# Conditioning products of the first norm on four sequences, and the modulation's products and loads in another order

### What does this kernel compute?

```python
# layer 1: AdaLN, attention with 16 small heads
scale, shift = split(emb @ W_emb + b_emb)          # one row per sequence
xn = rms_norm(x, g_norm) * (1.0 + scale) + shift
q, k, v = split(xn @ W_qkv); q, k = rms_norm(q), rms_norm(k)
o = softmax(q k / 4) v;  h = o + o @ W_out
# layer 2: causal attention with biases, and a residual
x = x + attn2(h)
# layer 3: adaLN-Zero block
shift1, scale1, gate1, shift2, scale2, gate2 = split(cond @ ada_w + ada_b, 6)
x1 = ln(x) * (1.0 + scale1) + shift1
x3 = x + gate1 * (attention16x128(x1) @ out_w + out_b)
x2 = ln(x3) * (1.0 + scale2) + shift2
x3 = x3 + gate2 * (gelu(x2 @ ffn_w1 + ffn_b1) @ ffn_w2 + ffn_b2)
# layer 4: quantised gated FFN (ternary weights, 8-bit activations), and a residual
out = x + bitlinear(relu(gate)**2 * up)
```

### Which lines change?

The first norm's products take `cond` itself, with four columns, and VectorE reads each of the four results as broadcast over its 32 tokens. The scale is multiplied into `xT` first, then the rms factor, then the shift is added. TensorE no longer waits there for `cond_spread`, and its warming products stand after each of the two products. The quarters of the modulation and the loads of `rows`, `w_out2` and `ada_w[1]` change places.

```diff
--- before.py
+++ after.py
@@ -166,7 +166,7 @@
                 t = t.rearrange("p (a b c) -> p a b c", a=shape[0], b=shape[1])
             return t
 
-        ss_ps, mod_ps = bank(0, cols=N), [bank(1, KD, N, cols=KD * N), bank(5, KD, N, cols=KD * N)]
+        ss_ps, mod_ps = bank(0, cols=N), [bank(1, KD, B, cols=KD * B), bank(5, KD, B, cols=KD * B)]
         kT_ps, qT_ps, v_ps = ps[:, 2:4, 0:N], bank(6, KD, N, cols=KD * N), [bank(0, cols=D), bank(0, cols=D)]
         ksum_ps, qsum_ps = ps[:, 4:6, 0:N], bank(1, NQ, KD, 2, cols=H)
         q2T_ps, k2T_ps = [bank(3, cols=N), bank(2, cols=N)], bank(1, KD, N, cols=KD * N)
@@ -216,10 +216,10 @@
             ("in_w1_apply", w1_apply[:, :, :], a["w1_apply"]),
             ("in_w_qv2", w_qkv2[:, Q1:V1 + 1, :, :], a["w_qv2"]),
             ("in_ada0", ada_w[:, 0, :, :], a["ada_w"][0]),
+            ("in_w_out2", w_out2[:, :, :], a["w_out2"]),
+            ("in_ada1", ada_w[:, 1, :, :], a["ada_w"][1]),
             ("in_rows", rows[:, :], a["rows"]),
-            ("in_w_out2", w_out2[:, :, :], a["w_out2"]),
             ("in_pack3", pack3[:, :], a["pack3"]),
-            ("in_ada1", ada_w[:, 1, :, :], a["ada_w"][1]),
             ("in_ada2", ada_w[:, 2, :, :], a["ada_w"][2]),
             ("in_w_qkv_g0", w_qkv[0][:, :, :, :], a["w_qkv"][0]),
             ("in_w_qkv_g1", w_qkv[1][:, :, :, :], a["w_qkv"][1]),
@@ -338,16 +338,15 @@
             pe.wait_ge(sem("ones_set"), 1)
             pe.wait_ge(sem("xsq_made"), 1)
             accumulate(ss_ps, [(ones[:, :], xsq[:, k, :]) for k in range(KD)]).then_inc(sem("ss_made"), 1)
-            keep_warm(2, 7)
-            pe.wait_ge(sem("cond_spread"), 1)
+            loaded(pe, "in_pack1")
             for c, name in enumerate(("in_w_scale", "in_w_shift")):
                 loaded(pe, name)
                 for m in range(KD):
-                    last = accumulate(mod_ps[c][:, m, :], [(w_emb[:, c, k, m * P:(m + 1) * P], cond_rep[:, k, :]) for k in range(KD)])
+                    last = accumulate(mod_ps[c][:, m, :], [(w_emb[:, c, k, m * P:(m + 1) * P], cond[:, k, :]) for k in range(KD)])
                 last.then_inc(sem("mod1_made"), 1)
-            keep_warm(2, 7)
+                keep_warm(2, 7)
             loaded(pe, "in_w_k1")
             for k in range(KD):
                 pe.wait_ge(sem("xn_made"), k + 1)
@@ -433,6 +432,7 @@
                 mm(sc_ps[:, g, :], identb[:, :], causalb[:, :], start=True, stop=False)
             head_out(1)
             pe.wait_ge(sem("fold_kept"), KD)
+            pe.wait_ge(sem("cond_spread"), 1)
             ada(0, 0, 2).then_inc(sem("shift1_made"), 1)
 
             pe.wait_ge(sem("w1_apply_made"), KD)
@@ -458,12 +458,12 @@
             for k in range(KD):
                 last = mm(v_ps[1], o2T[:, k, :], w_qkv2[:, V1, k, :], start=False, stop=(k == KD - 1))
             last.then_inc(sem("v_made2"), 1)
-            ada(2, 0, 1)
 
             pe.wait_ge(sem("x_biased"), KD)
             pe.wait_ge(sem("shifted2"), 1)
             for c in range(2):
                 mm(y2_ps[c], xT[:, c, :], ident[:, :], start=True, stop=False)
+            ada(1, 0, 2)
             head_out(2)
             ada(0, 2, 4).then_inc(sem("scale1_raw"), 1)
 
@@ -558,8 +558,8 @@
                     last.then_inc(sem("y3_last_made"), 1)
 
 
-            ada(2, 1, 2).then_inc(sem("mod_made_scale2"), 1)
-            ada(1, 0, 4).then_inc(sem("mod_made1"), 1)
+            ada(1, 2, 4).then_inc(sem("mod_made1"), 1)
+            ada(2, 0, 1)
 
             def sizes_spread(j):
                 pe.wait_ge(sem("wsum_made"), (2, 3)[j])
@@ -568,6 +568,7 @@
                 mm(wsum_ps[:, cols], ones[:, :], wsum[:, cols], start=True, stop=True).then_inc(sem("wsum_spread"), 1)
 
             feature_major(1)
+            ada(2, 1, 2).then_inc(sem("mod_made_scale2"), 1)
             project_qk(0)
             project_v(0)
             head_scores(0)
@@ -805,19 +806,26 @@
             V.tensor_scalar(kscale[:, 1:2], kscale[:, 2:3], odd, HD ** -0.5, ALU.mult, ALU.mult).then_inc(sem("kscale_made"), 1)
 
             mark("b_scale_made", V.tensor_scalar(b_scale[:, :], b_emb[:, 0:KD], 1.0, None, ALU.add).then_inc(sem("vector_steps"), 1))
+            def spread(t):
+                return t.unsqueeze(2).broadcast_to([P, B, T])
+            def seqs(t):
+                return t.rearrange("p (b t) -> p b t", t=T)
+            dve.wait_ge(sem("vector_steps"), at["b_scale_made"])
+            dve.wait_ge(sem("mod1_made"), 1)
+            for k in range(KD):
+                mark(f"xn_scaled{k}", V.scalar_tensor_tensor(seqs(xn[:, k, :]), spread(mod_ps[0][:, k, :]), b_scale[:, k:k + 1], seqs(xT[:, k, :]),
+                                                             ALU.add, ALU.mult).then_inc(sem("vector_steps"), 1))
             dve.wait_ge(sem("rstd0_made"), 1)
             for k in range(KD):
-                mark(f"xn_rms{k}", V.scalar_tensor_tensor(xn[:, k, :], xT[:, k, :], g_norm[:, k:k + 1], rstd0[:, :], ALU.mult, ALU.mult
+                dve.wait_ge(sem("vector_steps"), at[f"xn_scaled{k}"])
+                mark(f"xn_rms{k}", V.scalar_tensor_tensor(xn[:, k, :], xn[:, k, :], g_norm[:, k:k + 1], rstd0[:, :], ALU.mult, ALU.mult
                                                           ).then_inc(sem("vector_steps"), 1))
-            dve.wait_ge(sem("mod1_made"), 1)
+            dve.wait_ge(sem("mod1_made"), 2)
             for k in range(KD):
                 dve.wait_ge(sem("vector_steps"), at[f"xn_rms{k}"])
-                mark(f"xn_scaled{k}", V.scalar_tensor_tensor(xn[:, k, :], mod_ps[0][:, k, :], b_scale[:, k:k + 1], xn[:, k, :], ALU.add, ALU.mult
-                                                             ).then_inc(sem("vector_steps"), 1))
-            dve.wait_ge(sem("mod1_made"), 2)
-            for k in range(KD):
-                dve.wait_ge(sem("vector_steps"), at[f"xn_scaled{k}"])
-                V.scalar_tensor_tensor(xn[:, k, :], mod_ps[1][:, k, :], b_emb[:, KD + k:KD + k + 1], xn[:, k, :], ALU.add, ALU.add
+                V.scalar_tensor_tensor(seqs(xn[:, k, :]), spread(mod_ps[1][:, k, :]), b_emb[:, KD + k:KD + k + 1], seqs(xn[:, k, :]), ALU.add, ALU.add
                                        ).then_inc(sem("xn_made"), 1)
```

### What does the profiler show before the change?

One profiled execution on the slowest core, in us unless ns is written; L12 is line 12 of the kernel. 1 busy time (PEld: TensorE's weight loads), 2 busy tenths in 40 slices (PEclk: granted clock), 3 DMA queues, 4 the chain that ended last, 5 costly groups with the idle time before them and its releaser, 6 DMA issues.

```text
span 93.0 us, 2067 instructions; the slowest of 8 cores (90.4 to 93.0 us)
## 1 busy us (share of the span) xinstructions
PE 84.3 (91%) x814; PEld 64.6 (70%) x814; DVE 56.8 (61%) x157; ACT 33.2 (36%) x83; POOL 16.5 (18%) x43
## 2 busy tenths in 40 slices
PE   5968989889968899999999999999998999979980
PEld 1456868678857697796799489859856998434450
DVE  0592048613966722375386979977789905857961
ACT  5120468433520413369408231312035871305000
POOL 6586305832000060000000000000003800000000
PEclk9999999999999999999999999999999988888888
DMA  1969999999999999999898999930000000000002
GB/s 27 161 214 325 288 334 336 303 297 358 351 298 333 330 330 309 326 316 357 286 364 298 353 338 328 314 141 0 0 0 0 7 0 0 0 0 0 4 0 56
DMA packets 4043, 18.78 MB, mean 202 GB/s; under 512 B 577, under 2 KB 962, under 8 KB 2754
## 3 DMA queue, kind: packets, MB, share of 16 engines
q1 hardware_dynamic: 3890, 18.59, 63.4%
q10 hardware_dynamic: 144, 0.07, 0.2%
HBM read 18.52 MB, written 0.13 MB: 201 GB/s over the span
## 4 chain that ended last, share of the span: by engine, by line
PE 71%; DVE 12%; DMA 6%; ACT 4%; issue 3%; SPq 1%; DVEq 0%; ACTq 0%
PE ps L327 30%; PE ps L333 9%; PE ps L548 6%; DMA w_emb<-in_w_emb 6%; PE ps L614 4%; PE ps L596 4%; PE ps L537 3%; PE ps L502 2%; PE ps L527 2%; PE ps L417 2%; DVE pT L852 1%; ACT vblk L667 1%; PE ps L557 1%; PE ps L474 1%; PE ps L355 1%
## 5 line engine op out<-in xcount | busy, mean ns | idle before, releaser
L333 PE MATMUL ps<-warm 128*128 128x512 bf16 x48 | 14.4, 452 | 1.1 <-POOL warm L253 1.1
L327 PE MATMUL ps<-xmT,w_qkv_g 128*128 128x128 f32 x112 | 13.4, 277 | 0.0
L327 PEld LDWEIGHTS ps<-xmT,w_qkv_g 128*128 128x128 f32 x112 | 12.8, 192 | 0.0
L333 PEld LDWEIGHTS ps<-warm 128*128 128x128 bf16 x48 | 5.2, 111 | 7.2 <-issue 5.4
L734 ACT ACTIVATE kh<-ps,pack 128x128 f32<-128x128 f32 x16 | 4.6, 368 | 9.1 <-PE ps L327 7.1
L327 PE MATMUL ps<-w_qkv_g,xmT 128*128 128x512 f32 x16 | 7.6, 599 | 0.0
L316 POOL TENSOR_TENSOR xc<-mod,rows 128x256 f32<-128x256 f32 x1 | 1.4, 1430 | 33.2 <-DVE mod L874 33.2
L327 PE MATMUL ps<-ada_w,cond_rep 128*128 128x256 f32 (+1 forms) x28 | 6.2, 357 | 0.0
L548 PE MATMUL ps<-w_out,aT 128*128 128x256 f32 x24 | 5.9, 388 | 0.0
L930 DVE TENSOR_TENSOR qh<-ps,pack 128x512 f32<-128x512 f32 x4 | 2.8, 690 | 4.6 <-PE ps L327 4.6
L548 PEld LDWEIGHTS ps<-w_out,aT 128*128 128x128 f32 x24 | 4.4, 190 | 1.0 <-issue 0.5
(11 more groups left out here) (190 smaller groups left out, 155.2 us busy)
## 6 DMA issues: line engine op xcount, KB each, us to landing
w_qkv_g<-in_w_qkv SPq DMA_DIRECT2D x4, 1536.0 KB, 28.6
w_out<-in_w_out SPq DMA_DIRECT2D x2, 1024.0 KB, 34.9
w_ff<-in_w_ff SPq DMA_DIRECT2D x2, 1024.0 KB, 39.9
ada_w<-in_ada_w SPq DMA_DIRECT2D x3, 512.0 KB, 14.1
wgu<-in_w_gate_up SPq DMA_DIRECT2D x1, 1408.0 KB, 27.1
rows<-in_rows SPq DMA_DIRECT2D x1, 1152.0 KB, 13.1
wdn<-in_w_down SPq DMA_DIRECT2D x1, 768.0 KB, 33.0
w_emb<-in_w_emb SPq DMA_DIRECT2D x2, 256.0 KB, 4.4
```

Of the source, the lines that this page charges most:

```text
L327: last = mm(dst, w, m, start=(k == 0), stop=(k == len(pairs) - 1))
L333: mm(ps[:, b, :], warm[:, :], warm[:, :].unsqueeze(1).broadcast_to([P, 4, P]), start=True, stop=True)
```

### How long did it take before?

| what | before |
|---|---|
| median of 3 runs | 95.21 us (94.72 to 95.25) |
| profiled execution's own time | 94.94 us |
| its span on the slowest core (core 0) | 93.0 us |
| spans of the eight cores | 90.4 to 93.0 us |
| TensorE busy | 84.3 us (91%) |
| VectorE busy | 56.8 us (61%) |
| ScalarE busy | 33.2 us (36%) |
| TensorE busy from 8 to 12 us | 3.88 of 4 us |
| TensorE busy from 32 to 60 us | 27.66 of 28 us |
| `rows`, load from issue to landing | 13.1 us, issued at 6.84 us |

### What happened to the run time?

Run time went up by 2.3%.

The changed kernel takes 97.11 us (median of 6 runs, 96.68 to 97.72), the kernel before beside it 95.13 us (94.70 to 95.63). The ratio is 1.0228, 95% interval 1.0183 to 1.0273: slower by 2.3%. The profiled execution took 96.68 us; its cores span 91.2 to 94.7 us, those of before 90.4 to 93.0 us. The loss lies between 5 and 15 us, in TensorE's own pieces.

The account below looks back on a forecast made before the run. The prediction took the start as bound by the shift weights' arrival, not arithmetic. It summed 0.1 us there and 0.2 us from modulation, slightly more on some cores, to a 0.4 us gain: 94.8 us, between 94.1 and 95.5 us.

Parts of the forecast that it names:

- Scale and shift weights bound the start, so what stands ahead of their load is free: Kernel start: shift weights landing at 7.30 us set the pace; reordered scaling, dropped spread wait and two removed warming products are hidden.
- Narrowing the shift product saves 0.1 us: First norm: four columns instead of 128 leave weight loads, 0.97 us of 1.16 us, so about 0.1 us is gained.
- The other side: Around 8 to 12 us: narrow products and removed warming lower TensorE's clock, about 96.5 us; slower by over 1%: 0.06.
- The reordered modulation starts the first projection of layer 3 0.2 us earlier: Before layer 3: moving a modulation product earlier lets transposes start near 31.35 us, projection 0.2 us earlier, reaching the end.
- The `rows` load lands later and harms nobody: Reordered loads: the rows load lands some 2.5 us later, still ahead of its readers on the path.
- VectorE's new order of passes is hidden: First norm: multiplying the scale in before the normalising factor is hidden by the shift-weight DMA; two shift passes remain behind the product.

### Why was the prediction wrong?

The main cause of the measured 2.3% is the product width together with the place of the warming: with four columns per product and only warming products behind them, TensorE's clock was at its lower level, 1.2 GHz, on all eight cores for the key projection, whose eight unchanged pieces took 1.91 us and not 1.13 us on the slowest core. The first scores there start 1.93 us later. The runs set width and warming place apart:

| products | warming as before | warming moved |
|---|---|---|
| 128 columns | 1.0000 (the kernel before) | 1.0031; 1.0046 with the rest of the change |
| 4 columns | 1.0096; 1.0073 with the rest of the change | 1.0228 (the whole change) |

- Scale and shift weights bound the start, so what stands ahead of their load is free. This is the step that failed. It priced the warming products and the wide products by their time alone, which was indeed hidden behind a load that landed at 7.3 us. It left out what they did for TensorE's clock, which outlasts the load. Moving the warming alone costs 0.3%, narrowing alone 1.0%, the whole change with both 2.3%: more than their sum. One reason can be that all eight cores of the changed kernel are slow at the key projection, so that a core which is also slow at the end of the kernel (granted clock 0.81 from about 76 us; two cores that were equally late at 15 us ended 1.6 us apart by it) has both losses; with the narrow products alone the slowest profiled core had only the first. No run separates this.
- Narrowing the shift product saves 0.1 us. Right at the higher clock level: eight four-column pieces took 0.95 to 1.06 us against 1.16 us for wide ones. At the lower level they took 1.71 us, and on the slowest core they ran at that level.
- The other side was named, and its mechanism was right: narrow products and removed warming let the clock fall from 8 to 12 us. It was given 6 in 100 and 96.5 us, and 97.11 us was measured. The chance was the larger mistake. The size was also added up short: half of the 3.88 us that TensorE was busy from 8 to 12 us is 1.94 us, which gives 96.7 us on top of the forecast of 94.8 us and 97.15 us on top of 95.21 us. That the first scores did start 1.93 us later is in part luck, as the stretch wasn't the one that was counted. On cores 1 and 5 the clock had never risen: the narrow products, the warming behind them and the key projection all ran at half pace, up to 12.7 us. Against that, TensorE no longer idled for the shift weights, as it had for 1.09 us before. And the time is that of the slowest of eight cores: in the profile of the kernel with the narrow products alone two slow cores were enough, in a kernel that is 1.0% slower.
- The reordered modulation starts the first projection of layer 3 0.2 us earlier. Right: the stretch from the output product to that projection went from 3.93 to 3.75 us. With this part alone the kernel took 94.69 us against 94.78 us (ratio 0.9990, 0.9959 to 1.0021), so that such a gain reaches the end of the kernel isn't shown.
- The `rows` load lands later and harms nobody. Right: its first reader on GpSimd started at 22.22 us and not 19.99 us, and with only the modulation and the loads reordered the time did not rise.
- VectorE's new order of passes is hidden. Right only in the main. With warming in its old places, the rest of the change takes 95.60 us and narrow products alone 95.59 us, so the order adds no more than the modulation's 0.2 us can cover. But it isn't always hidden: with all changed except the warming places, the key projection waited 0.27 to 0.37 us for `xn` on four of eight cores, as VectorE was still at its `rms` passes when the shift product was done.

The Trainium skill, "TensorE: Matmul & The Clock Gate", section "What's actually happening", has 1.2 GHz as the default and says that recent busy-ness releases it. The runs agree in part: with wide products in the same places every profiled core was at the higher level by the key projection, and with narrow ones two to eight of the eight cores were not. But the profile's busy time doesn't tell the two apart, since one core was busy for 9.00 of 9 us and stayed at the lower level for most of them. That narrow products count as less activity is the likeliest reading, and is argued, not measured.

What no run shows is why one core of an execution kept the clock and its neighbour didn't. In the changed kernel the first narrow product started at 4.74 to 5.84 us, and the two cores whose clock never rose, at 5.02 and 5.12 us, are neither the first nor the last. Also open is the 0.5% that stayed with wide products in the changed kernel, of which 0.3% goes with the moved warming.

### What carries over to other kernels?

Near the start of a kernel, or behind any wait, a TensorE instruction is worth two things, its result and its hold on the clock. Before narrowing a product or moving a filler because it sits in a load's shadow, look at what runs behind it at the higher level, and price that at the lower one. When the clock depends on the start of each core, one slow core in eight can be enough: look at the same unchanged instruction on all cores, not at the mean, and see whether a core that starts slow is slow at the end too.

### What did the runs show of the hardware that was not expected?

- The profile's busy time doesn't tell whether the clock rises. With two more warming products ahead, one core was busy without a gap from 5 to 14 us, with two groups of eight 128x4 pieces in it, and stayed at the lower level until past 13 us. With 128-column pieces in those places no core in the profiles of four kernels was at the lower level for the key projection.
- Float32 pieces with four columns are no cheaper than their weight loads: 0.95 us for eight at the higher level, where eight weight loads took 0.97 us and eight pieces of 128 columns 1.05 us.
- The granted clock in the records read 1.00 on cores where unchanged pieces took 1.7 times their usual length (1.91 us against 1.13 us). The length of a known piece is the better clock.
- In the last fifth of the kernel some cores had a granted clock of 0.81 and others 1.00, in one execution: 16 warming products took 4.38 us on the one and 3.62 us on the other. In the profile of the kernel before these were cores 0 and 1 alone.
- Clock levels split the cores of one execution of one program by 3.7 us at the first scores (16.24 us against 12.54 us).
